# Transposed probabilities of two units at a time, in the scores' banks

## The chip, the cores and the metric

The kernel runs on one core of one Trainium2 chip. Its time is device microseconds of one execution; the median of three runs before the change is 811.45 us (808.33 to 813.88). The engines are TensorE (PE; its weight loads are listed as PEld), VectorE (DVE), ScalarE (ACT), GpSimd (POOL) and SyncE (SP).

## The reference

A decoder block in fp32 on 64 sequences of 64 tokens of width 128: self-attention, cross-attention to a context of 64 x 64 tokens, and a mixture of eight experts of which each token takes two. The change lies in the cross-attention, cut here to what is computed:

```python
q = jnp.einsum('bsd,hde->bhse', queries, Wq)     # 16 heads of 64
k = jnp.einsum('bsd,hde->bhse', keys, Wk)
v = jnp.einsum('bsd,hde->bhse', values, Wv)
scores = jnp.einsum('bhqe,bhke->bhqk', q, k) / jnp.sqrt(jnp.float32(HD))
scores = jnp.where(tril, scores, NEG_INF)
attn = jax.nn.softmax(scores, axis=-1)
out = jnp.einsum('bhqk,bhke->bhqe', attn, v)
return out.transpose(0, 2, 1, 3).reshape(B, S, H * HD) @ Wo
...
x = x + _L0_attn_ref(_layernorm(x), ...)
x = x + _L0_xattn_ref(ctx_1024, _layernorm(x), ctx_1024, ...)
x = x + _L0_ffn_ref(_layernorm(x), ...)          # top 2 of 8 experts by softmax of the gate
```

## The kernel before, in words

The program has four stages in a row: self-attention, cross-attention with the routing of tokens to experts, the experts, and the sum of each token's two results. Only the second is touched. It works in 16 steps of four sequences (256 tokens, two tiles of 128). Each engine has its own program, a list of instructions written out by hand; engines meet only at semaphores. All engines run the same loop over steps `s`, and in each step four slots `u` = 0 to 3; `n = 4 * s + u` numbers the units. A unit is eight of the 16 heads for one tile of 128 tokens, 128 x 512 scores. Slots 0 and 1 belong to the first tile, 2 and 3 to the second; the two units of one tile are a pair. `live(i, n)` says whether the thing with number i exists, so the first steps fill the pipeline and three steps behind the last one drain it.

What a step does for different steps at once:

- Fills for step s+1: in each slot TensorE makes two heads' pairs of q and of k (L944 to L946, six products each) and a part of v (L953 to L955), from split operands, in banks p0 and p1; ScalarE copies them out (L720, L727, L742).
- Scores for step s: in slots 0 and 2 TensorE makes the scores of both units of the pair in 64x64 tiles (L1000) into banks st0 and st1 and adds the causal mask by two products with the identity (L1007). VectorE takes the maximum of a unit (L791) and subtracts it into `low` (L794, counted by `lowered`); ScalarE takes the exponential (L736); VectorE sums (L778), inverts (L780) and multiplies (L783, counted by `normalised`) into `probs`. VectorE's order in an even slot is: normalise the unit before, add the residual, maximum and subtraction of this unit, then the routing; in an odd slot: maximum and subtraction first, then normalise the unit before.
- Values: a unit's probabilities are transposed by TensorE with four products (L976) into bank pt, copied by ScalarE to `pT` (L716, `p_copied`) and multiplied by v in 64x64 tiles (L987) into banks o0 and o1. Unit n-2 is transposed in slot n, and unit n-3 has its values in slot n: each slot has one transpose and one value burst, ahead of the scores where there are scores. In even slots ScalarE copies both o banks to `oT` (L711), and in odd slots TensorE multiplies a tile's `oT` by wo (L1045, eight products of two passes) into bank m; VectorE adds it to x (L804).
- Routing, two and three steps behind: layer norm (L872, L891, L819), transposes (L1033) and logits (L1053) in bank m, to which VectorE adds a bias in slot 3 (L879, `sorted`), the top two (L835 to L847, which ends with the mask), two small products that count tokens per expert (L1015, L1016) into bank st0 in slot 1, and their evaluation on VectorE (L854 to L868). GpSimd sends the rows to memory. The layer norm of the next steps' x, its transposes (L1024) and their split (L883) are in slot 0 too.

All eight PSUM banks are in use: st0, st1, p0, p1, o0, o1, pt, m. TensorE's waits around the change: the last of four transposes in an even slot waits until both score banks are free (`lowered`), and in slot 2 until VectorE has read the counts out of st0 (`placing`). The output projection in slot 3 waits for `sorted`, as it writes bank m. VectorE's multiplication L783 of unit n-1 waits for `p_transposed` of n-2.

## Time and profile before

| what | value |
|---|---|
| median of three runs | 811.45 us (808.33 to 813.88) |
| the profiled execution | 811.86 us, of which the span is 810.0 us |
| busy over the span | TensorE 666.4 us (82%), VectorE 573.5 (71%), ScalarE 449.7 (56%), GpSimd 261.6 (32%) |
| cross-attention and routing | about 230 to 633 us; first scores at 249.8 |
| TensorE's clock over the run | 0.932 of 2.4 GHz, 1.00 through most of this stage |
| last chain | input transfers of the final sum, 1.3% of the span |

The profile is of one execution. Its times are counted from the start of the span. The busy share of TensorE says that it works, not that it is at its peak; which engine the others wait for is read from the waits.

### The profile page before, as it was taken

To read this page: it belongs to the slowest core of one execution; us is meant where nothing else is said; L and a number is where in the kernel's file an instruction comes from. 1 tells how busy PE (TensorE), PEld (TensorE's weight loads), DVE (VectorE), ACT (ScalarE), POOL (GpSimd) and SP (SyncE) were. 2 spreads that over 40 slices of the span, in tenths; PEclk is the share of its full clock that TensorE was granted. 3 is DMA by queue.
4 is the path that set the end of the run, shared out by engine and by line. 5 is a ranking of instruction groups with operands and counts; after the bars stand their busy time and mean duration, and the time that the engine had idled before them with its cause. 6 is when DMAs were issued, how large, how long until landed. Compare 5 with 4: busy or idle time off the path is not lost. (4 is left out here: it accounts for less than half of the span.)

```text
span 810.0 us, 25063 instructions
## 1 busy us (share of the span) xinstructions
PE 666.4 (82%) x8867; PEld 588.9 (73%) x8867; DVE 573.5 (71%) x1642; ACT 449.7 (56%) x990; POOL 261.6 (32%) x354
## 2 busy tenths in 40 slices
PE   3788888888649999999999999999661499999930
PEld 2666666667438888888888888888550499999930
DVE  4677877876555777888888888977744367777715
ACT  3465655655326766666666666666420377777720
POOL 3122122122021112333333333332224057777640
PEclk9799999999859999999999999999985599999975
DMA  8101001001124000000000000000004122222109
GB/s 269 36 15 28 20 19 26 19 19 27 29 68 206 9 9 16 21 18 20 20 20 20 20 20 20 13 14 15 16 14 86 47 72 75 72 73 70 53 8 311
DMA packets 45433, 39.11 MB, mean 48 GB/s; under 512 B 14768, under 2 KB 41009, under 8 KB 45120
## 3 DMA queue, kind: packets, MB, share of 16 engines
q1 hardware_dynamic: 34704, 26.86, 11.6%
q0 software_dynamic: 4544, 8.47, 3.4%
q10 hardware_dynamic: 6128, 3.02, 1.4%
q8 instruction: 35, 0.57, 0.3%
q14 instruction: 22, 0.18, 0.1%
HBM read 24.48 MB, written 14.76 MB: 48 GB/s over the span
## 5 line engine op out<-in xcount | busy, mean ns | idle before, releaser
L1132 POOL DMA_INDIRECT results_by_token<-ex_y,ex_dest x78 | 79.8, 1023 | 25.3 <-issue 22.9
L1243 PE MATMUL ex_o<-ex_w_now,ex_hT 128*128 128x128 f32 x624 | 75.7, 275 | 0.0
L791 DVE TENSOR_REDUCE ca_neg_max<-ca_st 128x8 f32<-128x512 f32 x64 | 43.3, 677 | 44.3 <-PE ca_st L1007 26.1
L1243 PEld LDWEIGHTS ex_o<-ex_w_now,ex_hT 128*128 128x128 f32 x624 | 72.9, 192 | 0.0
L676 POOL DMA_INDIRECT rows_by_expert<-ro_rows,ro_place_u x64 | 63.6, 994 | 22.6 <-issue 22.3
L365 DVE TENSOR_REDUCE sa_z<-sa_ps_s 128x8 f32<-128x512 f32 x64 | 43.3, 676 | 38.9 <-PE sa_ps_s L463 37.9
L1045 PE MATMUL ca_m<-ca_wo,ca_oT 128*128 128x128 f32 x512 | 65.4, 283 | 2.3 <-DVE ro_logits L879 2.3
L1232 PE MATMUL ex_h<-ex_xT_hi,ex_w_now 128*128 128x256 f32 x312 | 63.2, 300 | 1.7 <-DVE ex_xT_lo L1204 1.7
L1156 ACT ACTIVATE ex_hT<-ex_h,ex_b_now 128x256 f32<-128x256 f32 x156 | 61.7, 473 | 5.0 <-PE ex_h L1232 4.5
L1045 PEld LDWEIGHTS ca_m<-ca_wo,ca_oT 128*128 128x128 f32 x512 | 62.4, 198 | 2.5 <-issue 2.5
L720 ACT COPY ca_q<-ca_p 128x512 f32<-128x512 f32 x64 | 37.6, 588 | 47.0 <-PE ca_p L946 46.9
L742 ACT COPY ca_v<-ca_p 128x512 f32<-128x512 f32 x64 | 37.4, 584 | 39.6 <-PE ca_p L955 39.3
L274 ACT ACTIVATE sa_probs<-sa_ps_st 128x512 f32<-128x512 f32 x64 | 38.5, 602 | 25.3 <-PE sa_ps_st L525 24.3
L1232 PEld LDWEIGHTS ex_h<-ex_xT_hi,ex_w_now 128*128 128x128 f32 x312 | 50.1, 199 | 2.0 <-DVE ex_w_now L1201 2.0
L778 DVE TENSOR_REDUCE ca_sums<-ca_raised 128x8 f32<-128x512 f32 x64 | 43.5, 680 | 10.3 <-ACT ca_raised L736 9.7
L711 ACT COPY ca_oT<-ca_o 128x512 f32<-128x512 f32 x64 | 34.4, 589 | 29.4 <-PE ca_o L987 28.8
L976 PE MATMUL ca_pt<-ident,ca_probs 128*128 128x128 f32 x256 | 41.2, 275 | 10.2 <-DVE ro_place L855 6.6
L783 DVE TENSOR_TENSOR ca_probs<-ca_raised,ca_recip 128x512 f32<-128x512 f32 x64 | 45.8, 715 | 2.9
L230 POOL TENSOR_TENSOR sa_var_eps<-sa_mean_var,sa_eps 128x2 f32<-128x2 f32 x16 | 3.1, 194 | 138.4 <-DVE sa_mean_var L374 129.9
L976 PEld LDWEIGHTS ca_pt<-ident,ca_probs 128*128 128x128 f32 x256 | 31.3, 140 | 20.5 <-DVE ro_place L855 7.4
L794 DVE TENSOR_TENSOR ca_low<-ca_st,ca_neg_max 128x512 f32<-128x512 f32 x64 | 44.3, 691 | 2.2
L1232 PE MATMUL ex_h<-ex_xT_lo,ex_w_now 128*128 128x256 f32 x156 | 45.1, 289 | 0.0
(198 smaller groups left out, 2022.9 us busy)
## 6 DMA issues: line engine op xcount, KB each, us to landing
ex_rows<-rows_by_expert SPq DMA_DIRECT2D x39, 130.0 KB, 2.2
w<-in_ff_w SPq DMA_DIRECT2D x2, 2048.0 KB, 9.9
co_both<-results_by_token SPq DMA_DIRECT2D x8, 512.0 KB, 8.1
ca_keys<-in_ctxT SPq DMA_DIRECT2D x16, 128.0 KB, 2.1
out_x<-x_sb ACTq DMA_DIRECT2D x8, 256.0 KB, 6.2
results_by_token<-ex_y,ex_dest POOLq DMA_INDIRECT x78
sa_scratch_even<-sa_att SPq DMA_DIRECT2D x32, 32.0 KB, 1.6
sa_attT<-sa_scratch_even SPq DMA_DIRECT2D x8, 128.0 KB, 2.1
```

What stands on the lines that cost most here:

```text
L365: nc.vector.tensor_reduce(z[:, b % 2, :, MAX_ROW:MAX_ROW + G1], ps_s[:, :].rearrange("p (a g k) -> p a g k", a=2, g=G1), axis=AX.X, op=ALU ...
L676: nc.gpsimd.indirect_dma_start(rows_dram, at, out_rows[:, 1 - par, t, k, :], None)\
L778: nc.vector.tensor_reduce(sums[:, :], raised[:, old, :, :], axis=AX.X, op=ALU.add).then_inc(S["summed"], 1)
L783: tt(probs[:, old, :, :], raised[:, old, :, :], recip[:, :].unsqueeze(2).broadcast_to([P, HALF, SEQ]), ALU.mult)\
L791: nc.vector.tensor_reduce(neg_max[:, u % 2, :], scores, axis=AX.X, op=ALU.max, negate=True)\
L794: tt(low[:, u % 2, :, :], scores, neg_max[:, u % 2, :].unsqueeze(2).broadcast_to([P, HALF, SEQ]), ALU.add)\
L976: ins = nc.tensor.transpose(ps_pt[:, a * P:(a + 1) * P], probs[:, r, 2 * a:2 * a + 2, :].rearrange("p b k -> p (b k)"), ident[:, :])
L1045: ins = nc.tensor.matmul(ps_m[:, 0:P], oT[:, t, c // 2, c % 2, :, :].rearrange("p b q -> p (b q)"), wo[:, c, :], start=(c == 0), stop=(c = ...
L1132: nc.gpsimd.indirect_dma_start(result_dram, at, y[:, q, h, :], None, bounds_check=TOPK * BATCH * SEQ - 1, oob_is_err=False)\
L1156: nc.scalar.activation(hT[:, par, c, :], ps_h[c][:, 0:ROWS], ACT.Gelu_apprx_tanh, bias=b1_now[:, par, c:c + 1]).then_inc(S["gelu"], 1)
L1232: ins = nc.tensor.matmul(ps_h[c][:, 0:ROWS], left, right[:, par, :], start=left is hi and right is xT_hi, stop=right is xT_lo)
L1243: ins = nc.tensor.matmul(ps_o[q][:, h * P:(h + 1) * P], hT[:, q, c, h * P:(h + 1) * P], w2_now[:, (slot - 1) % SLOTS, c, :], start=(c == 0 ...
```

## The change

The probabilities of both units of a pair are transposed together, in the odd slots, between the fills of k and the output projection. They go to banks st0 and st1, once both units of the pair just scored are out of them. ScalarE copies both banks in that slot, behind the exponential. `probs` has four buffers in place of two. Both units' values stand together ahead of the scores in the even slots, in one burst of 64x64 tiles. The routing's counts get the bank that the transposes had. The waits move accordingly: TensorE waits in odd slots, ahead of the value fill, for both copies, for the copies of `oT`, for the score banks and for the fills' copies. VectorE's wait for `p_transposed` keeps its number.

```diff
-    probs, pT = f32("probs", 2, HALF, SEQ), f32("pT", 2, 4, P)
+    probs, pT = f32("probs", 4, HALF, SEQ), f32("pT", 2, 4, P)
-    ps_pt, ps_m = pb("pt"), pb("m")
+    ps_counts, ps_m = pb("counts"), pb("m")
@@ scalar, slot @@
-                if live(n - 2, 4 * STEPS):
-                    wait(act, S["p_transposed"], n - 1)
-                    wait(act, S["pv_product"], n - 3)
-                    nc.scalar.copy(pT[:, u % 2, :, :].rearrange("p a n -> p (a n)"), ps_pt[:, :]).then_inc(S["p_copied"], 1)
...
+                if u % 2 and live(n - 3, 4 * STEPS):
+
+                    wait(act, S["p_transposed"], n - 1)
+                    wait(act, S["pv_product"], n - 3)
+                    for r in range(2):
+                        nc.scalar.copy(pT[:, r, :, :].rearrange("p a n -> p (a n)"), ps_st[r][:, :]).then_inc(S["p_copied"], 1)
@@ vector, slot @@
                         wait(dve, S["inverted"], n)
                         wait(dve, S["p_transposed"], n - 2)
-                        tt(probs[:, old, :, :], raised[:, old, :, :], ...
+                        tt(probs[:, (u - 1) % 4, :, :], raised[:, old, :, :], ...
...
-                    nums = ps_st[0][:, 0:2 * TPS * E].rearrange("p (w t e) -> p w t e", w=2, t=TPS)
+                    nums = ps_counts[:, 0:2 * TPS * E].rearrange("p (w t e) -> p w t e", w=2, t=TPS)
@@ tensor, slot @@
-                if r == 0 and live(n, 4 * STEPS):
-                    wait(pe, S["filled"], 12 * (s + 1) - 1)
-                    if not live(n - 2, 4 * STEPS):
-                        wait(pe, S["lowered"], n)
-                if live(n - 3, 4 * STEPS):
-                    wait(pe, S["p_copied"], n - 2)
-                    if r == 1:
-                        wait(pe, S["o_copied"], n - 3)
-                if live(n - 2, 4 * STEPS):
-                    wait(pe, S["normalised"], n - 1)
-                    wait(pe, S["p_copied"], n - 2)
-                    for a in range(4):
-                        if a == 3 and r == 0 and live(n, 4 * STEPS):
-                            wait(pe, S["lowered"], n)
-                            if u == 2:
-                                wait(pe, R["placing"], 6 * (s - 3) + 3)
-                        ins = nc.tensor.transpose(ps_pt[:, a * P:(a + 1) * P],
-                                                  probs[:, r, 2 * a:2 * a + 2, :].rearrange("p b k -> p (b k)"), ident[:, :])
-                    ins.then_inc(S["p_transposed"], 1)
-                if live(n - 3, 4 * STEPS):
-                    owner, tile, old = ((1 - par, 0), (1 - par, 1), (1 - par, 1), (par, 0))[u] + (1 - r,)
-                    for a in range(4):
-                        ... (values of one unit)
-                    ins.then_inc(S["pv_product"], 1)
+                if r == 0 and live(n - 4, 4 * STEPS):
+                    owner, tile = ((1 - par, 0), (1 - par, 1))[t]
+                    for old in range(2):
+                        for a in range(4):
+                            ... (values of one unit)
+                        ins.then_inc(S["pv_product"], 1)
                 (scores and masks, unchanged)
@@ counts @@
-                    wait(pe, S["lowered"], cap(n, 4 * STEPS))
-                    nc.tensor.matmul(ps_st[0][:, 0:TPS * E], tri[:, :], by_expert, start=True, stop=True)
+                    nc.tensor.matmul(ps_counts[:, 0:TPS * E], tri[:, :], by_expert, start=True, stop=True)
...
                 (fills of q and k, transposes of x, unchanged)
+                if r == 1 and live(n - 3, 4 * STEPS):
+
+                    wait(pe, S["normalised"], n - 1)
+                    wait(pe, S["lowered"], cap(n + 1, 4 * STEPS))
+                    for i in range(2):
+                        for a in range(4):
+                            ins = nc.tensor.transpose(ps_st[i][:, a * P:(a + 1) * P],
+                                                      probs[:, (u - 3 + i) % 4, 2 * a:2 * a + 2, :].rearrange("p b k -> p (b k)"),
+                                                      ident[:, :])
+                        ins.then_inc(S["p_transposed"], 1)
                 (output projection, unchanged)
+                if r == 1 and live(n - 3, 4 * STEPS):
+                    wait(pe, S["p_copied"], n - 1)
+                    wait(pe, S["o_copied"], n - 3)
+                if r == 1 and live(n + 1, 4 * STEPS):
+                    wait(pe, S["lowered"], n + 1)
+                    wait(pe, S["filled"], 12 * (s + 1 + u // 3) - 1)
                 if live(s + 1, STEPS):
                     v_fill(s, par, u)
```

## Rows read from the trace of the kernel before

**Rows 1.** Windows: us, busy of PE, PEld, DVE, ACT, POOL (instructions), PEclk, DMA share, GB/s

```profile
300.00:600.00 300.00, 284.40 (x5052) 251.88 (x5050) 243.03 (x817) 188.21 (x369) 98.52 (x143) 0.99 0.06 17
...
575.00:580.00 5.00, 2.50 (x40) 2.01 (x42) 4.66 (x20) 0.63 (x1) 0.88 (x2) 1.00 0.02 3
580.00:585.00 5.00, 4.54 (x104) 3.55 (x96) 3.81 (x10) 2.44 (x5) 3.25 (x5) 0.66 0.08 27
```

**Rows 2.** Line L1015 from 310 to 560 us: durations, first and last start

```profile
L1015 PE MATMUL ca_st<-ro_mask,ro_tri x12: 182/183/183, 312.6 to 553.2; 128*128 128x16 bf16 x12
```

**Rows 3.** Waits from 290 to 600 us: total us, times, longest us

```profile
DVE ca_neg_max L791 <- PE ca_st L1007: 17.9, 9, 2.1
...
PE ca_pt L976 <- DVE ro_place L855: 6.6, 13, 0.9
```

**Rows 4.** Timeline of PE, 400 to 425 us: start us, length us, instruction, count

```profile
405.32 0.33 PE L976 MATMUL ca_pt<-ident,ca_probs 128*128 128x128 f32 x1 [0.43 <-DVE ro_place L855]
...
406.09 1.11 PE L1000 MATMUL ca_st<-ca_k,ca_q 64*64 64x64 f32 x64
...
410.80 0.60 PE L976 MATMUL ca_pt<-ident,ca_probs 128*128 128x128 f32 x4
411.33 0.69 PE L987 MATMUL ca_o<-ca_pT,ca_v 64*64 64x64 f32 x32
411.95 0.39 PE L944 MATMUL ca_p<-ca_xT_hi,ca_wq_hi 128*128 128x256 f32 x1
412.17 0.28 PE L945 MATMUL ca_p<-ca_xT_hi,ca_wq_lo 128*128 128x256 f32 x1
412.29 0.28 PE L946 MATMUL ca_p<-ca_xT_lo,ca_wq_hi 128*128 128x256 f32 x1
...
413.49 1.95 PE L1045 MATMUL ca_m<-ca_wo,ca_oT 128*128 128x128 f32 x16
...
415.97 0.60 PE L976 MATMUL ca_pt<-ident,ca_probs 128*128 128x128 f32 x4
...
417.02 1.11 PE L1000 MATMUL ca_st<-ca_k,ca_q 64*64 64x64 f32 x64
...
420.99 0.60 PE L976 MATMUL ca_pt<-ident,ca_probs 128*128 128x128 f32 x4
```

**Rows 5.** Timeline, 394.9 to 402.8 us: the first scores of the turn before

```profile
395.21 1.11 PE L1000 MATMUL ca_st<-ca_k,ca_q 64*64 64x64 f32 x64
```

**Rows 6.** Timeline of DVE, 400 to 425 us

```profile
401.50 0.69 DVE L794 TENSOR_TENSOR ca_low<-ca_st,ca_neg_max 128x512 f32<-128x512 f32 x1
...
405.09 0.17 DVE L855 TENSOR_TENSOR ro_place<-ro_filled,ca_st 128x16 f32<-128x16 f32 x1
...
408.57 0.69 DVE L791 TENSOR_REDUCE ca_neg_max<-ca_st 128x8 f32<-128x512 f32 x1 [0.20 <-DVE ca_stats L807]
...
410.75 0.69 DVE L794 TENSOR_TENSOR ca_low<-ca_st,ca_neg_max 128x512 f32<-128x512 f32 x1
...
412.31 0.69 DVE L783 TENSOR_TENSOR ca_probs<-ca_raised,ca_recip 128x512 f32<-128x512 f32 x1
412.92 0.17 DVE L879 TENSOR_TENSOR ro_logits<-ca_m,ro_bg 128x16 f32<-128x16 f32 x1
...
418.92 0.69 DVE L791 TENSOR_REDUCE ca_neg_max<-ca_st 128x8 f32<-128x512 f32 x1 [2.15 <-PE ca_st L1007]
...
423.44 0.69 DVE L794 TENSOR_TENSOR ca_low<-ca_st,ca_neg_max 128x512 f32<-128x512 f32 x1
```

**Rows 7.** Timeline of ACT, 400 to 425 us: a copy of two banks

```profile
417.34 1.07 ACT L711 COPY ca_oT<-ca_o 128x512 f32<-128x512 f32 x2
```

**Rows 8.** Timeline, 243 to 267 us: ahead of the first scores

```profile
249.00 0.42 PE L953 MATMUL ca_p<-ca_wv_hi,ca_ctx_hi 128*128 128x512 f32 x1
249.20 0.59 ACT L727 COPY ca_k<-ca_p 128x512 f32<-128x512 f32 x1 [0.33 <-PE ca_p L946]
```

**Rows 9.** Timeline, 582 to 612 us: a projection in the drain

```profile
593.68 3.38 PE L1045 MATMUL ca_m<-ca_wo,ca_oT 128*128 128x128 f32 x16
```

More of the change, by code:

```diff
@@ L782, in normalise @@
                         wait(dve, S["p_transposed"], n - 2)
-                        tt(probs[:, old, :, :], raised[:, old, :, :], recip[:, :].unsqueeze(2).broadcast_to([P, HALF, SEQ]), ALU.mult)\
+                        tt(probs[:, (u - 1) % 4, :, :], raised[:, old, :, :], recip[:, :].unsqueeze(2).broadcast_to([P, HALF, SEQ]), ALU.mult)\
                           .then_inc(S["normalised"], 1)
@@ L979, in slot @@
-                if live(n - 3, 4 * STEPS):
-                    owner, tile, old = ((1 - par, 0), (1 - par, 1), (1 - par, 1), (par, 0))[u] + (1 - r,)
-                    for a in range(4):
-                        for h1 in range(2):
-                            h = 4 * a + 2 * h1 + old
-                            for b in range(2):
-                                keys_of = slice(64 * b, 64 * b + 64)
-                                ins = nc.tensor.matmul(ps_o[b][64 * h1:64 * h1 + 64, (2 * a + old) * SEQ:(2 * a + old + 1) * SEQ],
-                                                       v_all[keys_of, owner, tile, HD2 * h:HD2 * h + HD2],
-                                                       pT[keys_of, old, a, 64 * h1:64 * h1 + 64], start=True, stop=True,
-                                                       tile_position=(64 * b, 64 * h1), skip_group_check=True)
-                    ins.then_inc(S["pv_product"], 1)
+                if r == 0 and live(n - 4, 4 * STEPS):
+                    owner, tile = ((1 - par, 0), (1 - par, 1))[t]
+                    for old in range(2):
+                        for a in range(4):
+                            for h1 in range(2):
+                                h = 4 * a + 2 * h1 + old
+                                for b in range(2):
+                                    keys_of = slice(64 * b, 64 * b + 64)
+                                    ins = nc.tensor.matmul(ps_o[b][64 * h1:64 * h1 + 64, (2 * a + old) * SEQ:(2 * a + old + 1) * SEQ],
+                                                           v_all[keys_of, owner, tile, HD2 * h:HD2 * h + HD2],
+                                                           pT[keys_of, old, a, 64 * h1:64 * h1 + 64], start=True, stop=True,
+                                                           tile_position=(64 * b, 64 * h1), skip_group_check=True)
+                        ins.then_inc(S["pv_product"], 1)
@@ L1012, in slot @@
                     wait(pe, R["mask"], s - 2)
-                    wait(pe, S["lowered"], cap(n, 4 * STEPS))
                     by_expert = taken[:, :, :].rearrange("p t e -> p (t e)")
-                    nc.tensor.matmul(ps_st[0][:, 0:TPS * E], tri[:, :], by_expert, start=True, stop=True)
-                    nc.tensor.matmul(ps_st[0][:, TPS * E:2 * TPS * E], ones[:, :], by_expert, start=True, stop=True)\
+                    nc.tensor.matmul(ps_counts[:, 0:TPS * E], tri[:, :], by_expert, start=True, stop=True)
+                    nc.tensor.matmul(ps_counts[:, TPS * E:2 * TPS * E], ones[:, :], by_expert, start=True, stop=True)\
                       .then_inc(R["counted"], 1)
```

## The prediction, made before the changed kernel ran

> **What bounds the kernel now.** I read the busy time by stage first, then the waits of the cross-attention stage, then one turn of it on TensorE and on VectorE. The stage in which every changed line lies takes the stretch from 250 to 618 us, and in it TensorE is busy 284 of 300 us, VectorE 243 [rows 1]. One turn (four slots, two pairs of units) lasts (553.2 - 312.6) / 11 = 21.87 us, between twelve records of the same count product [rows 2]. VectorE waits once a turn, some 2.1 us, for the scores; TensorE waits for VectorE only before the last transpose of slot 2, until the routing has read its counts out of bank st0: 6.6 us over 13 turns [rows 3]. So the turn is TensorE's own work end to end, with VectorE only 2.1 us behind. That small reserve is what the new order spends.
>
> **The price of TensorE's pieces** [rows 4]. Four transposes last 0.60 us to the end of the last and take 0.53 of the queue, of which 0.09 is the change to 64x64 tiles: 0.87 for eight in a row (0.60 less 0.27 for the last one's own length, over three: 0.11 each). A value burst is (417.02 - 415.97) - 0.53 = 0.52. Behind a value burst that ends in 128x128 work the same pair costs 411.95 - 410.80 = 1.15, and the first fill product takes 0.22 where the next takes 0.12. An excursion into 64x64 tiles therefore costs 0.09 + 0.10 + 0.10 = 0.3 us. The fills of q and k: 413.49 - 411.95 - 0.10 = 1.44. Output projection and value fill: 415.97 - 413.49 = 2.48. A pair of value bursts with its change of tiles: 2 x 0.52 + 0.09 = 1.13.
>
> **What goes.** Two excursions a turn, 0.6 us. The wait for the routing's counts: the first half of the turn is 21.87 - 10.93 = 10.94 (scores at 406.09 and 417.02), and the pieces in it are 3.97 + 0.53 + 0.62 + 0.07 + 1.54 + 2.48 + 1.05 = 10.26 (value fill's end, pair, counts, fills, projection, pair), so that wait with its restart takes 0.68 of it.
>
> **What comes, first wait: the transposes need both scores' banks.** They stood in a bank of their own; now slot 1 transposes only when both units of the pair just scored have been lowered. In VectorE's order that is late: maximum and subtraction of unit 0, then all the routing of slot 0, then unit 1. From the first score product to the end of the second subtraction it is 402.19 - 395.21 = 6.98 us in one turn, 424.13 - 417.02 = 7.11 in the next, 7.05 on the mean [rows 5, 6]. TensorE would be there at 3.97 (420.99 - 417.02) + 0.07 for the counts + 1.44 = 5.48 [rows 4]. It waits about 1.6 us (some of it already ahead of the counts, whose mask VectorE also makes; the end is the same). VectorE's end to TensorE's start is 0.06 (405.26 to 405.32) [rows 4, 6]. Behind the waiting transposes stand output projection, value fill, both value bursts and the next scores, and so VectorE itself. First half: 7.05 + 0.06 + 0.87 + 2.48 + 1.13 = 11.59, against 10.94: +0.65.
>
> The Trainium skill (Perfetto Trace Analysis, Matmuls) wants independent matmul groups rotated through different PSUM banks, so that one group's evacuation overlaps the next group. This change gives a bank of its own to 32 columns of counts and takes one from the transposes; by that rule it loses, by the excursions alone it would win; the rows side with the rule in slot 1.
>
> **Second wait, in a circle.** VectorE still waits, before it multiplies the probabilities of unit 2 in slot 3, for the transpose of unit 0 (that line is not changed, although there are four buffers now). Till now that was done in slot 2. Now it is done behind the fills of slot 3. Counted from the scores of slot 2: the slot's own work 410.80 - 406.09 = 4.71, fills 1.44, so transposes at 6.15; the first four end at 6.75. VectorE would be at the multiplication at 5.6 (scores to maximum 1.9 from 417.02 to 418.92, and 412.31 - 408.57 = 3.74 from there): it stalls 1.2 us, starts at 6.81, and then adds the logits' bias, 0.61 later, 0.17 long [rows 6]: 7.59. The output projection in slot 3 writes bank m and so waits for just that. TensorE is through its eight transposes at 7.02 and starts at 7.65: 0.63 lost. Second half: 7.65 + 2.48 + 1.13 = 11.26 against 10.93: +0.33. VectorE's stall itself is inside its reserve. The same circle in slot 1 costs nothing: the multiplication starts 412.31 - 411.44 = 0.87 behind the end of the subtraction, and the first four transposes end 0.06 + 0.60 = 0.66 behind it. That is 0.2 us of cover; were it gone, VectorE, which has no idle time from there to slot 2's maximum, would pass the lack on.
>
> **Third wait, for the two copies**, ahead of the value fill: two bank copies by ScalarE take 1.07 [rows 7]; 0.2 behind the transposes, ready 1.3 behind them, while the output projection lasts 1.7. Costed at nothing; if that cover went it would be tenths a half turn. In slot 3 of turn 0 there is no projection yet: 0.9 us there. The fourth, for the fills' copies, bites once, before turn 0: the value fill (started at 249.00) has to wait for the copy of k that ends at 249.79 [rows 8]: +0.8.
>
> **The sum.** Turns 3 to 13: 11 x (0.65 + 0.33) = +10.8. The others are estimates by the same pieces. Turn 14: +0.9. Turn 2, with little routing yet ahead of the second subtraction: +0.5. Turn 1, without routing and so with both banks free in time: only the two excursions, -0.6. Start and turn 0: 0.8 + 0.3 = +1.1. Together +12.7 up to the last turn. In the drain the order is kinder: before the last projections a transpose, a copy and a value burst stood one behind the other twice, now once. By the order of the code the projection at 593.68 starts some 2.5 us earlier against the last scores; and it took 3.38 us at the lower clock where the same 16 products take 1.95 [rows 4, 9]. I bound the drain by -2.4 (the lower clock stays) and -5.6 (all at 2.4 GHz) and take -4. Net +8.7 us on the profiled run's 811.86: 820.5. The median of the runs is 811.45, so this is +1.1%. The rest of the kernel (self-attention before, experts and combination behind) is touched by nothing and shifts as a block.
>
> **Rivals.**
> (a) *Only the first wait bites* (the bias add or the projection has more room than I read). Second half 6.15 + 0.87 + 2.48 + 1.13 = 10.63, -0.30; turns 3 to 13 +3.9, all others +0.7, drain -4: 812.5. For it: the second wait is a chain of four steps, each some tenths. Against: each of them stands in code and rows. Chance 0.17.
> (b) *The other side: TensorE stays the bound.* Place: slot 1's transposes. It decides where the second subtraction ends by 5.5 us behind the scores instead of 7.05, and the multiplication in slot 3 need not wait. Then a turn is 3.97 + 0.07 + 1.44 + 0.87 + 2.48 + 1.13 = 9.96 plus 10.63: 20.6, or -1.3 in 12 turns, with -0.6 + 1.1 - 4 for the rest: 793. The Trainium skill (TensorEngine Tiling, Key Properties) says that a change of tiling mode drains TensorE, and this case prices what fewer of them give. Against: both turns shown have the late subtraction, and VectorE has no idle time in that leg. Chance 0.08.
> (c) *The clock.* With 1.6 us of waiting in slot 1 and 0.6 in slot 3 the granted clock could fall to 1.2 GHz. From 575 to 580 us TensorE was busy 2.50 of 5 us, and the next 5 us ran at 0.66 [rows 1]; slot 1's waits, broken only by two fills, are as dense as that. One fall costs some 1.4 us (3.38 against 1.95). One in every other turn gives 829, one in each 838. Chance 0.12; against: the waits of 0.6 in 13 turns never cost it.
>
> **Numbers.** Main case 0.63, with 816 to 825 as its own range (leg 6.98 or 7.11 is 1 us over the turns, the drain 1.6 each way, the second wait 2). A change of 1% (8.1 us) is about what a measurement can tell from none. The main case lies just over that line (819.6): I give it 0.42 slower and 0.21 the same. Slower 0.42 + 0.12 and 0.02 of (a), same 0.21 + 0.14 and 0.01, faster 0.07 + 0.01. The range goes from (a) to the clock's milder form: 811 to 828.
>
> **What would show it.** First subtraction of slot 1 to first transpose: 0.1 us, and a line "PE transposes, waited for VectorE's subtraction" of some 0.8 us a turn, another of similar size for the mask; the multiplication L783 waiting on the transposes by about 1.2 us once a turn; the projection L1045 waiting on the bias add by 0.6; the count product's period 22.85 instead of 21.87; and the experts starting about 9 us later. A period under 21.9 with TensorE free of waits says (b); the period at 22.2 with no wait of L1045 says (a); a clock under 0.95 in the stage says (c). If the drain gave nothing, the total would be 824.

## The result and the profile after

The changed kernel takes 828.08 us (median of four runs, 827.74 to 828.37), the kernel before 809.89 on the same chip: a ratio of 1.0231, 95% interval 1.0205 to 1.0257. It is slower, as forecast, but by about twice as much: 820.5 us (+1.1%) was predicted, and 828.08 (+2.3%) lies just above the range of 811 to 828. The profiled run took 827.74 us, span 825.9, against 811.86 and 810.0 before; the sums below compare these two. The experiments were measured in several sessions, each beside the kernel before, whose medians there lie between 807.17 and 808.43 us; every ratio is to the kernel before of the same session.

The profile of the kernel after, busy time by window (columns as in [rows 1]):

```profile
300.00:603.00 303.00, 275.45 (x4864) 242.18 (x4863) 226.12 (x777) 181.80 (x356) 94.28 (x135) 0.99 0.05 16
```

TensorE is busy 275 of 303 us, where it was busy 284 of 300 [rows 1], and its granted clock is still 0.99. These windows don't hold the same turns. Turns 3 to 13 (turns are counted from 0, each from the scores of slot 0 to the next scores of slot 0) take 257.20 us with 236.55 of TensorE's work in them; before, they took 240.61 with 234.77, at a granted clock of 1.00 both times. So 16.6 us came with 1.8 us more busy time: TensorE hardly works longer, it waits. What for is told by the waits from 290 to 610 us (total us, times, longest us):

```profile
DVE ca_neg_max L792 <- PE ca_st L990: 44.0, 23, 3.2
...
DVE ca_probs L784 <- PE ca_st L1023: 16.9, 14, 1.3
...
PE ca_counts L997 <- DVE ro_mask L848: 10.0, 13, 2.9
...
PE ca_st L1023 <- DVE ca_low L795: 9.3, 14, 1.9
PE ca_m L1037 <- DVE ro_logits L880: 8.8, 14, 1.1
```

Before, TensorE had one such row that came in every turn, 6.6 us [rows 3]. Now it has three with 28.1 us, each met about once a turn. VectorE's row for the scores reads 44.0 us instead of 17.9, but a part of these waits stands in another row, with "issue" in place of the scores (12.5 us in 6 waits before, 5.3 in 2 after). With both rows it is 49.3 us in 25 waits instead of 30.4 in 15. Neither engine is the bound of the turn any more: each waits for the other in its part of it. One turn on TensorE (start us, length us, instruction, count; in brackets the idle time before it and what ended it):

```profile
426.89 1.11 PE L983 MATMUL ca_st<-ca_k,ca_q 64*64 64x64 f32 x64
...
431.62 0.18 PE L997 MATMUL ca_counts<-ro_mask,ro_tri 128*128 128x16 bf16 x1 [0.61 <-DVE ro_mask L848]
...
434.06 1.09 PE L1023 MATMUL ca_st<-ident,ca_probs 128*128 128x128 f32 x8 [0.58 <-DVE ca_low L795]
434.98 1.95 PE L1037 MATMUL ca_m<-ca_wo,ca_oT 128*128 128x128 f32 x16
...
437.56 1.16 PE L970 MATMUL ca_o<-ca_pT,ca_v 64*64 64x64 f32 x64
438.54 1.39 PE L983 MATMUL ca_st<-ca_k,ca_q 64*64 64x64 f32 x64
439.86 0.72 PE L990 MATMUL ca_st<-ca_later_keys,ca_ident_r 128*128 128x512 f32 x2
...
444.95 1.04 PE L1023 MATMUL ca_st<-ident,ca_probs 128*128 128x128 f32 x8
446.49 2.05 PE L1037 MATMUL ca_m<-ca_wo,ca_oT 128*128 128x128 f32 x16 [0.50 <-DVE ro_logits L880]
...
450.15 1.05 PE L983 MATMUL ca_st<-ca_k,ca_q 64*64 64x64 f32 x60
```

The first half (slots 0 and 1) is 438.54 - 426.89 = 11.65 us, the second 450.15 - 438.54 = 11.61. The transposes of slot 1 wait for VectorE. Those of slot 3 don't, but the projection behind them does. And one line was not in the forecast: the 64 score products of slot 2 take 1.39 us (439.86 - 438.54 = 1.32 to the masks behind them), where those of slot 0 take 1.11 (1.04 to the masks). The same turn on VectorE:

```profile
433.31 0.69 DVE L795 TENSOR_TENSOR ca_low<-ca_st,ca_neg_max 128x512 f32<-128x512 f32 x1
...
444.19 0.20 DVE L781 RECIPROCAL ca_recip<-ca_sums 128x8 f32<-128x8 f32 x1
445.66 0.69 DVE L784 TENSOR_TENSOR ca_probs<-ca_raised,ca_recip 128x512 f32<-128x512 f32 x1 [1.26 <-PE ca_st L1023]
446.27 0.17 DVE L880 TENSOR_TENSOR ro_logits<-ca_m,ro_bg 128x16 f32<-128x16 f32 x1
```

The subtraction in the first line ends at 434.00, 7.11 behind the scores, and the transposes start at 434.06. The multiplication L784 stands ready behind the reciprocal and waits 1.26 us for the transposes. The bias add behind it ends at 446.44, and the projection starts at 446.49.

**The account.** Time up to the scores of turn 15, after less before, with the forecast in brackets: start and turn 0 +0.97 (+1.1), turn 1 +0.13 (-0.6), turn 2 +0.68 (+0.5), turns 3 to 13 +16.6 (+10.8), turn 14 +1.10 (+0.9); together +19.5 (+12.7). The drain gives back 3.0 (4) up to the first transpose of the experts, which starts at 652.60 us instead of 636.15; another 0.6 us, which no step had, is given back behind it. Over turns 3 to 13 the first halves sum to 127.2 us, where 11 x 11.59 = 127.5 was forecast. The second halves sum to 129.9, where 11 x 11.26 = 123.9 was. So 6.1 of the missing 7.2 us lie in the second halves: 11.6 instead of 11.26 in most turns, and 12.39, 12.67 and 12.10 in turns 4, 5 and 12.

### The profile page after: what moved, and what is told of

Same layout as the page of the kernel before. It is cut to its first block and busy times, and to the rows that moved or that the text cites. A ratio compares the mean times of both kernels' runs of the same rounds, so it can differ in the third digit from the quotient of the medians.

```text
span 825.9 us, 24954 instructions
## 1 busy us (share of the span) xinstructions
PE 665.4 (81%) x8867; PEld 584.0 (71%) x8867; DVE 564.8 (68%) x1642; ACT 449.9 (54%) x990; POOL 263.3 (32%) x354
## 5 line engine op out<-in xcount | busy, mean ns | idle before, releaser
L1037 PE MATMUL ca_m<-ca_wo,ca_oT 128*128 128x128 f32 x512 | 65.3, 282 | 9.1 <-DVE ro_logits L880 9.1
L1037 PEld LDWEIGHTS ca_m<-ca_wo,ca_oT 128*128 128x128 f32 x512 | 61.3, 196 | 12.3 <-issue 7.7
L784 DVE TENSOR_TENSOR ca_probs<-ca_raised,ca_recip 128x512 f32<-128x512 f32 x64 | 45.5, 711 | 21.2 <-PE ca_st L1023 18.8
L1230 PEld LDWEIGHTS ex_h<-ex_xT_hi,ex_w_now 128*128 128x128 f32 x312 | 49.3, 196 | 1.9 <-DVE ex_w_now L1199 1.9
L662 POOL TENSOR_TENSOR ro_var_eps<-ro_mean_var,ca_eps 128x2 f32<-128x2 f32 x16 | 3.1, 194 | 143.4 <-DVE ro_mean_var L892 143.4
L711 ACT COPY ca_oT<-ca_o 128x512 f32<-128x512 f32 x64 | 34.4, 589 | 17.9 <-PE ca_o L970 16.9
L731 ACT ACTIVATE ca_raised<-ca_low 128x512 f32<-128x512 f32 x64 | 40.6, 635 | 6.4 <-DVE ca_low L795 6.4
```

The costliest lines, as they stand in the source:

```text
L731: nc.scalar.activation(raised[:, u % 2, :, :].rearrange("p a k -> p (a k)"), low[:, u % 2, :, :].rearrange("p a k -> p (a k)"), ACT.Exp).t ...
L784: tt(probs[:, (u - 1) % 4, :, :], raised[:, old, :, :], recip[:, :].unsqueeze(2).broadcast_to([P, HALF, SEQ]), ALU.mult)\
L1037: ins = nc.tensor.matmul(ps_m[:, 0:P], oT[:, t, c // 2, c % 2, :, :].rearrange("p b q -> p (b q)"), wo[:, c, :], start=(c == 0), stop=(c = ...
L1230: ins = nc.tensor.matmul(ps_h[c][:, 0:ROWS], left, right[:, par, :], start=left is hi and right is xT_hi, stop=right is xT_lo)
```

## The experiments

**The two waits, one by one.** First the circle alone. The multiplication waits for transposes that are two units older, which the four buffers allow:

```
-                        wait(dve, S["p_transposed"], n - 2)
+                        wait(dve, S["p_transposed"], n - 4)
```

> The kernel after, but VectorE's multiplication of unit n-1 waits for the transposes of unit n-5 only (four buffers of probs allow it), so the circle in slot 3 is gone. Theory of the waits: the multiplication no longer stalls 1.2 us, the output projection of slot 3 no longer waits for the bias add (0.63 to 0.67 us a turn in 13 turns), the second half of a turn falls from 11.62 to 10.95 us and the whole by 8 to 9 us, to 819 to 820. Rival, that TensorE's instruction supply is what holds the stage: with the wait gone the burst of slot 0 starts without a lead too and shows the gap that slot 2's shows (0.25 us), so that the gain is 0.4 us a turn, 823.

Measured: 815.51 us, ratio 1.0085 (1.0053 to 1.0117), against 828.08 for the kernel after. The second half fell from 11.62 to between 10.61 and 10.77, but for turns 4 and 5 with 11.3. The rows of the multiplication waiting and of the projection waiting for the bias add are gone. From a turn of it (TensorE and VectorE):

```profile
432.24 1.17 PE L983 MATMUL ca_st<-ca_k,ca_q 64*64 64x64 f32 x64
...
437.99 0.69 DVE L784 TENSOR_TENSOR ca_probs<-ca_raised,ca_recip 128x512 f32<-128x512 f32 x1
439.31 1.95 PE L1037 MATMUL ca_m<-ca_wo,ca_oT 128*128 128x128 f32 x16
```

The saving is 12.6 us where some 8.5 were expected: the circle had cost 1.0 a turn, not 0.63. A part of the difference is the score run of slot 2, which took 1.08 to 1.12 us in turns 6 to 10 instead of 1.25 to 1.32, without being touched (up to the masks; in turns 11 to 13 it is 1.20 to 1.24 again). The second half of this turn is 442.87 - 432.24 = 10.63, the figure of rival (a), which was just this: only the first wait bites.

Then the first wait alone. VectorE's choice of experts moves from slot 0 into slot 1, behind the second subtraction; the count products move behind the output projection, and the exponentials of the choice to slot 1 of ScalarE:

```
 VectorE, slot:  if u % 2: maximum()
+                if u == 1 and live(s - 3, STEPS):   # top, shifted, which, chosen, mask
                 normalise()
 TensorE, slot:  output projection
+                if u == 1 and live(s - 3, STEPS):   # wait for the mask, two count products
                 v_fill(s, par, u)
```

> The kernel after, but VectorE does the choice of experts (top two to mask) in slot 1 behind the second subtraction instead of in slot 0 ahead of it; the count products follow the output projection and ScalarE's small exponential moves to slot 1. Theory of the waits: the second subtraction ends at 5.7 us behind the scores instead of 7.05, the first half falls from 11.58 to about 10.1 us; the second half stays at 11.6 to 11.7 as VectorE's 11.5 us from the first to the third maximum now nearly bind. Twelve turns at -1.4: 811. Rival, VectorE becomes the bound and takes the gain back in slot 2: half of it, 820.

Measured: 811.17 us, ratio 1.0037 (1.0018 to 1.0057). The count products moved by themselves gain nothing (829.33 us, below), so the gain is that of the choice of experts. The first half fell from 11.58 to 10.50, since the second subtraction now ends 5.6 to 5.8 us behind the scores. It is 0.4 more than expected. The transposes start 449.91 - 443.99 = 5.92 behind the scores, where the pieces give 3.97 + 1.44 = 5.41, and the counts now lie on the path, 0.1; the 0.5 has a name in the rows of the last of these kernels, below. The second half stays at 11.5 to 11.65 in turns 6 to 11. In it VectorE now comes late from the start:

```profile
454.50 1.11 PE L983 MATMUL ca_st<-ca_k,ca_q 64*64 64x64 f32 x64
457.36 0.69 DVE L792 TENSOR_REDUCE ca_neg_max<-ca_st 128x8 f32<-128x512 f32 x1 [0.20 <-DVE ca_stats L825]
```

The third maximum starts 2.86 us behind the scores of slot 2 and waits for no scores, only for VectorE's own work: in the kernel after it started 440.61 - 438.54 = 2.07 behind them and waited 0.36. So routing moved past the first half turns up in the second. And the score run of slot 2 takes 1.04 in all turns but 4 and 5 (2.11 and 2.39): the excess is gone.

Both together:

> Both edits together. Theory of the waits: halves of 10.1 and 11.0 us, a turn of 21.1, 803 in all, and so less than the kernel before (21.87 a turn, 810). Rival, VectorE becomes the bound (its work from the first maximum to the last residual is 19.7 us and its waits for scores sit in between): a turn of 21.8, 811.

Measured: 805.52 us, ratio 0.9964 (0.9946 to 0.9983), where 803 was expected; halves 10.50 and 11.35 instead of 10.1 and 11.0, the third maximum 3.05 to 3.13 behind the scores. The bound of the second half has gone over to VectorE.

**VectorE's share of the second half.** The same with the statistics for the next x tiles moved from slot 2 to slot 3:

```
-                if u == 2 and live(s + 3, STEPS):   # bn_stats, ahead of the third maximum; bn_aggr
+                if u == 3 and live(s + 3, STEPS):   # bn_stats behind the fourth subtraction; bn_aggr
```

> The two edits together (no circle in slot 3, choice of experts behind the second subtraction) and in addition the statistics of the next x (0.6 us, and 0.15 for their aggregate) on VectorE in slot 3 behind the fourth subtraction instead of ahead of the third maximum. In the kernel with the two edits the third maximum comes 3.05 to 3.13 us behind the scores instead of 1.9, and TensorE's transposes in slot 3 wait for the fourth subtraction: halves of 10.50 and 11.36. Theory, VectorE's leg binds there: with 0.75 us less ahead of it the second half falls to 10.65, and ten turns bring 7 us: 798 to 799. Rival, GpSimd's and VectorE's exchange over the reciprocal root, now late in slot 3, stalls VectorE by 0.8 us and what follows it takes the gain back: 805.

Measured: 804.09 us, ratio 0.9946 (0.9925 to 0.9967), nearer the rival's 805 than the 798 to 799 expected. The third maximum is early again, and another wait has taken the place, in slot 3:

```profile
435.02 2.05 PE L1030 MATMUL ca_m<-ca_wo,ca_oT 128*128 128x128 f32 x16 [0.44 <-DVE ro_logits L884]
436.16 1.02 DVE L897 TENSOR_SCALAR ca_xn<-x_sb,ca_mean_var,ca_rstd 128x128 f32 x2 [1.20 <-POOL ca_rstd L685]
```

The projection waits for the bias add once more, and the normalisation of x for GpSimd. Next therefore the bias add, moved directly behind the fourth subtraction, first in the kernel after by itself:

```
                 if u % 2:
                     maximum()
+                if u == 3 and live(s - 2, STEPS):   # logits = ps_m + bg, was behind normalise()
```

> The kernel after, with one line moved: VectorE adds the logits' bias in slot 3 directly behind the fourth subtraction, ahead of the normalisation. The circle stays (the multiplication still waits for the transposes of the same slot), but the output projection no longer hangs on it. Theory, the price of the circle is only that the bias add stands behind it: the projection follows the transposes without a gap, the second half falls from 11.62 to 10.7 to 10.95 us, the whole to 815 to 820, as in the kernel without the circle (815.5). Rival, VectorE's stall of 1.2 us itself costs (it comes late to the next maximum): 822 or more.

Measured: 815.5 us, ratio 1.0099 (1.0068 to 1.013). This separates the two ends of the circle. The multiplication still waits, 0.8 us a turn, but no one waits for it: the second half is 10.8 in turns 6 to 13. The score run of slot 2 stays at 1.25 to 1.32. What cost most of the time was the bias add behind the waiting multiplication, not the multiplication's own wait.

Both waits taken away, statistics in slot 3 and the early bias add:

> The kernel with no circle, late choice of experts and statistics in slot 3 (804.1 us), and the bias add directly behind the fourth subtraction. There the projection of slot 3 waited 0.44 us for the bias add, which stood behind the statistics and the normalisation. Theory: that wait goes, with its restart 0.5 us a turn, second half 11.2 to 10.7, 799. Rival, VectorE is the bound by then (its exchange with GpSimd costs it 1.2 us in slot 3): no change, 804.

Measured: 799.96 us, ratio 0.9906 (0.9883 to 0.9929): it is 0.9% under the kernel before, a small difference but outside its interval. One turn of it on TensorE (PE) and its weight loads (PEld):

```profile
435.62 1.11 PE L983 MATMUL ca_st<-ca_k,ca_q 64*64 64x64 f32 x64
...
439.71 0.19 PEld L945 LDWEIGHTS ca_p<-ca_xT_hi,ca_wq_hi 128*128 128x128 f32 x1 [0.40 <-ACT ca_k L722]
...
440.72 0.19 PEld L945 LDWEIGHTS ca_p<-ca_ctx_hi,ca_wk_hi 128*128 128x128 f32 x1 [0.23 <-ACT ca_v L748]
...
441.53 1.03 PE L1016 MATMUL ca_st<-ident,ca_probs 128*128 128x128 f32 x8
442.40 1.95 PE L1030 MATMUL ca_m<-ca_wo,ca_oT 128*128 128x128 f32 x16
...
446.12 1.11 PE L983 MATMUL ca_st<-ca_k,ca_q 64*64 64x64 f32 x64
452.27 1.03 PE L1016 MATMUL ca_st<-ident,ca_probs 128*128 128x128 f32 x8
453.14 1.95 PE L1030 MATMUL ca_m<-ca_wo,ca_oT 128*128 128x128 f32 x16
...
456.70 1.11 PE L983 MATMUL ca_st<-ca_k,ca_q 64*64 64x64 f32 x64
```

Transposes and projections start with no wait for VectorE. The turn is 10.50 + 10.58 = 21.08 us against 21.87 [rows 2]. Rival (b) had put it at 20.6, and the rows say what holds the first half: the fills of slot 1 wait for ScalarE's copies of k and of the values out of the fills' banks (0.40 and 0.23), and the two fills last 441.53 - 439.71 = 1.82 where they lasted 1.44 [rows 4]. The transposes that used to stand between them had covered this.

The same moves were not made in the kernel before. These runs show that VectorE's order decides whether the new order loses; they don't show that the new order itself is worth 0.9%, as some of the moves might help the old one too.

**The price of an excursion.** In both kernels, the fill of q put between the value burst and the scores, so that each pair of bursts becomes two excursions into 64x64 tiles:

```
 slot, r == 0:   value burst
+                q_or_k_fill(s, par, u, 0)
                 scores
-                q_or_k_fill(s, par, u, 0)
```

> The kernel before, but in slots 0 and 2 the fill of q stands between the value burst and the scores: one excursion into 64x64 tiles more in each. It prices an excursion in the kernel in which TensorE is the bound. As the prediction had it, 0.3 us each (0.09 into the small tiles, 0.20 out of them); as the kernel after suggests, 0.2 or less, as the first fill takes 0.22 behind the counts and the logits too. The scores of slot 0 come 0.7 us later besides, and the wait for the counts in slot 2 hangs on them: +0.7. A turn +1.3 (823 to 827) or +1.1 (820 to 824).

> The kernel after, but in slots 0 and 2 the fill of q stands between the value burst and the scores, so that no run of 64x64 products is longer than 64. Theory that the gap in slot 2's scores (0.25 us, up to 1.2 in turns 4 and 5) is the supply of instructions to a run of 128 short products: the gap is gone; one excursion more per half costs 0.2 to 0.3 each. Scores come 0.7 us later behind the values, and the first subtraction with them, but the fill behind them is gone, so a half changes by the excursion, and by +0.7 where VectorE's leg from the scores is what binds (slot 1). Turn: +0.4 -0.25 + 0.7, 12 turns +10, 838. Rival, that the gap comes from a fetch or a transfer at that moment: the gap stays at that time, whatever TensorE executes, and it is 841.

Measured: 827.16 us, ratio 1.0222 (1.0178 to 1.0266), and 845.44, ratio 1.0452 (1.0413 to 1.049), where 820 to 827 and 838 (or 841) were expected. A second half of the kernel before went from 10.93 to 11.28: one excursion costs 0.35, where 0.3 was read. The first half, where the routing leg hangs on the later scores, lost 1.05; so did the first half of the kernel after, 12.6 to 12.7 instead of 11.6. An excursion ahead of the scores thus costs its own price and all that VectorE's leg then starts later. In the kernel after with the run broken, the scores of slot 2 take nearly what those of slot 0 take, 1.10 to 1.14 us to the masks against 1.09 in turns 6 to 13:

```profile
425.78 1.17 PE L985 MATMUL ca_st<-ca_k,ca_q 64*64 64x64 f32 x64
...
437.54 1.16 PE L985 MATMUL ca_st<-ca_k,ca_q 64*64 64x64 f32 x64
```

**The gap in slot 2's scores.** The 1.3 us instead of 1.04 lies late in a run of 128 products of 64x64, 64 of values and 64 of scores: in turns 6 to 13 the longest pause in it, about 0.15 us, stands just ahead of product 119 to 125. Before, the longest run was 96. First theory: a long run outruns the supply of instructions to TensorE. The kernel before with the value burst of the even slots issued twice, a run of 128 as well:

> The kernel before, but in slots 0 and 2 TensorE issues the value burst twice (the second writes the same values again), so that 128 short products stand in a row there as in the kernel after, with everything else unchanged. Theory of the supply (a run of 128 short products outruns what feeds TensorE): the scores behind it take more than their 1.04 us, by some 0.2 in at least one slot of the later turns and by 0.5 to 1.2 us in turns 4 and 5, where the loop's instructions are fetched for the first time. By length alone 2 x 0.52 us a turn, 16 turns: 17 us, 825; with the gaps 828 to 830. Rival, that the gap belongs to the kernel after alone (its waits and the order of its other engines): 1.04 us everywhere, 825.

Measured: 837.6 us, ratio 1.0366 (1.032 to 1.0412), against 825 to 830 expected. The runs did stall, up to 2.3 us for the scores, but not alike: some of 128 took 1.04. Another thing came in, seen in the DMA traffic from 380 to 540 us (queue, transfers, MB, share):

```profile
q8 instruction: 29, 0.48, 1.2%
```

This queue brings instructions in blocks of 16 KB. In the kernels before and after it is idle from about 375 to 545 us, while the same turns repeat; with 64 more products a turn it is at work in every turn. The run therefore says nothing clean about length alone, but it shows what such a transfer does when it falls into a run of short products. The kernel after has it too, in turn 5, with a transfer at 367.4 us:

```profile
367.82 0.98 PE L983 MATMUL ca_st<-ca_k,ca_q 64*64 64x64 f32 x53
369.74 0.45 PE L983 MATMUL ca_st<-ca_k,ca_q 64*64 64x64 f32 x11 [0.94 <-issue]
```

"issue" says that TensorE waited for nothing but its own instructions. This hole opens 1.4 us behind the transfer. In turn 4 (a transfer at 342.9) the same run has a hole of 0.26, 2.4 us behind it. The long score runs of turns 4 and 5 stand in the other kernels with the new order too, with such a transfer just ahead of each (1.76 and 1.75 us without the circle, 1.88 and 2.08 in the fastest kernel). That is a coincidence in time; no run separated it. From turn 6 to 13 there is no such transfer inside a run, and the 0.25 remain.

Second theory: the stream of instructions starts too late behind the wait for the two copies. ScalarE copies each bank as soon as its own four transposes are through:

```
+                    wait(act, S["pv_product"], n - 3)
                     for r in range(2):
+                        wait(act, S["p_transposed"], n - 2 + r)
                         nc.scalar.copy(...)
```

> The kernel after, but ScalarE copies the first bank as soon as its four transposes are done and not only when all eight are. In slot 1 the second copy ends some 0.4 us earlier, and TensorE's sequencer, which stands before the value fill until then, begins 0.4 us earlier to hand over the 266 instructions up to the masks. The output projection still covers it, so no wait of TensorE itself goes. Theory of the lead: the scores of slot 2 take 1.04 to 1.1 us instead of 1.24 to 1.31 in turns 6 to 13, 0.2 us a turn, 2 us in all: 826. Rival, the gap has nothing to do with when the sequencer starts: 1.24 to 1.31 as before, 828.

Measured: 828.5 us, ratio 1.026 (1.023 to 1.029): no gain.

```profile
433.05 1.09 PE L1023 MATMUL ca_st<-ident,ca_probs 128*128 128x128 f32 x8 [0.58 <-DVE ca_low L795]
433.80 1.07 ACT L738 COPY ca_pT<-ca_st 128x512 f32<-128x512 f32 x2
...
437.54 1.38 PE L983 MATMUL ca_st<-ca_k,ca_q 64*64 64x64 f32 x64
```

The copies start 0.75 behind the transposes instead of 1.12 (435.18 - 434.06), and the gap is as it was. Only turns 4 and 5 got shorter, 11.67 and 11.75 instead of 12.40 and 12.67. The theory falls.

Third: where the choice of experts was moved, the gap went. Which of their moves did it? The kernel after with the two count products alone moved, once behind both fills and once behind the output projection:

```
-                if u == 1 ...: wait(pe, R["mask"], s - 2); two count products    # ahead of the fills
+                (the same, ahead of the transposes of slot 1)                     # first kernel
+                (the same, behind the output projection of slot 1)                # second kernel
```

> The kernel after, with the two count products of slot 1 issued behind both fills instead of ahead of them. TensorE then comes to them at 5.4 us behind the scores, when the mask (4.7) is there: its wait of 0.6 for the mask joins the wait for the second subtraction (7.1) as one of about 1.5, and the first half stays at 11.5 to 11.7. Open is why the 64 score products of slot 2 take 1.24 to 1.32 us where those of slot 0 take 1.04. Theory A, the gap belongs to the wait for the second subtraction itself and to the hand-over that follows it: it stays, 828. Theory B, it belongs to the place of the count products and their wait, ahead of the fills (a run with them moved behind the projection, together with the routing, had no gap): scores of slot 2 at 1.04, second half about 11.35, and 825.

> The kernel after, with only the two count products moved behind the output projection of slot 1, as in the run that moved the choice of experts too; the choice itself stays in slot 0 of VectorE, so the second subtraction stays late. The products, hidden in a wait so far, now lie on TensorE's path: 0.2 us in the first half, 11.7 to 11.9; VectorE's placing waits for them some tenths. Theory A, the gap in the scores of slot 2 comes from the late subtraction: it stays at 1.24 to 1.32, and the time is 830 to 833. Theory B, it comes from what stands in TensorE's queue between the fills and the scores: the scores take 1.04, the second half 11.35, and the time is 827 to 830.

Measured: 828.31 us, ratio 1.0251 (1.0229 to 1.0274), and 829.33, ratio 1.0273 (1.0254 to 1.0292). The first leaves everything as it was, gap included:

```profile
436.37 1.10 PE L1023 MATMUL ca_st<-ident,ca_probs 128*128 128x128 f32 x8 [1.04 <-DVE ca_low L795]
...
440.86 1.38 PE L983 MATMUL ca_st<-ca_k,ca_q 64*64 64x64 f32 x64
```

In the second the gap is gone from all turns but 4 and 5, with the late subtraction still there:

```profile
434.21 1.09 PE L1016 MATMUL ca_st<-ident,ca_probs 128*128 128x128 f32 x8 [1.10 <-DVE ca_low L795]
...
436.93 0.17 PE L1037 MATMUL ca_counts<-ro_mask,ro_tri 128*128 128x16 bf16 x1
...
438.83 1.11 PE L983 MATMUL ca_st<-ca_k,ca_q 64*64 64x64 f32 x64
...
446.52 2.05 PE L1030 MATMUL ca_m<-ca_wo,ca_oT 128*128 128x128 f32 x16 [0.50 <-DVE ro_logits L880]
```

So the late subtraction by itself does not make the gap; two small products between projection and value fill are enough to remove it. Its even turns have a second half of 11.34, as good as the forecast 11.26. The odd ones have 11.93, by a thing of its own (below). And what the gap gave back, the counts took in the first half, now on the path: 11.65 to 11.80 instead of 11.52 to 11.65.

## Why the prediction was right and wrong

**Right: the place and the sign.** TensorE ceased to be the bound for the two reasons named, and each taken away gave time back. By the granted clock of 0.99 over the stage and the three waits of about 0.6, 0.6 and 0.5 us, the rivals "the clock falls" and "TensorE stays the bound" are out, and the wait of L1037, met 14 times, rules out "only the first wait".

**First wait: right to the tenth.** 11.59 forecast, 127.2 / 11 = 11.57 on the mean. The leg of 6.98 and 7.11 us [rows 5, 6] is there again as 6.98 and 7.11; the code between scores and second subtraction was not touched, so a row of before could be carried over whole. The start 0.06 behind it came too.

Here the Trainium skill (Perfetto Trace Analysis, Matmuls), by whose rule matmul groups should rotate through different PSUM banks so that evacuation overlaps, agrees with the trace: with the transposes in the scores' banks the first half went from 10.95 to 11.57 us. But with the second subtraction moved forward the banks were shared as well, and the first half took 10.50: what cost the time is how late the shared banks came free.

**Second wait: right in its links, short in its size. This is the step that failed.** All four links showed: the multiplication waits (1.26 us, 1.2 forecast), the bias add follows, the projection waits for it (0.50 beside its restart, 0.63 forecast with it), and it starts late against the scores. The term that was mis-sized is the second half, 7.65 + 2.48 + 1.13 = 11.26, or +0.33 a turn. It measured 11.62 in most turns, +0.69, and +0.88 on the mean of turns 3 to 13. In turn 8 the transposes start 444.95 - 438.54 = 6.41 behind the scores (6.15 forecast), the projection 7.95 (7.65), the next scores 11.61 (11.26). So most of the excess is there before the wait itself. The sum was built from rows in which every piece ran at its smooth length, and three pieces did not:
- the score run of slot 2, costed inside the slot's 4.71 us, took 1.24 to 1.32 us instead of 1.04 in turns 6 to 13, about 0.25 a turn;
- 0.1 of each excursion saved was to be the faster first fill product, 0.12 instead of 0.22. Behind the logits and the counts, where no small tiles stand ahead, it still takes 0.2: 443.87 - 443.43 = 0.44 for three fill products against 0.36;
- after its wait the projection takes 2.05 instead of 1.95.

Together these are some 0.45 a turn, against a measured excess of 0.35; other pieces came out 0.1 shorter. The even turns of the last kernel above, without the gap, show 11.34.

**Turns 4, 5 and 12** added 0.8, 1.05 and 0.5 us that no step had. In 4 and 5 the score run has a hole with an instruction transfer ahead of it; in turn 4 the multiplication is long too, 1.03 us. In turn 12 it takes 1.25 us instead of 0.69, and the projection waits 1.06 instead of 0.50. A GpSimd operation starts 0.01 us ahead of it there. In the kernel with the counts behind both fills the same two start in the other order in turn 12, GpSimd's is the long one, and the second half takes 11.54. The first two lines are of the kernel after, the others of that kernel:

```profile
538.25 0.72 POOL L695 TENSOR_TENSOR ca_ctx_lo<-ca_keys,ca_ctx_hi 128x256 fp32r<-128x256 f32 x1
538.26 1.25 DVE L784 TENSOR_TENSOR ca_probs<-ca_raised,ca_recip 128x512 f32<-128x512 f32 x1 [1.26 <-PE ca_st L1023]
...
540.56 0.69 DVE L784 TENSOR_TENSOR ca_probs<-ca_raised,ca_recip 128x512 f32<-128x512 f32 x1 [1.26 <-PE ca_st L1023]
540.57 1.27 POOL L695 TENSOR_TENSOR ca_ctx_lo<-ca_keys,ca_ctx_hi 128x256 fp32r<-128x256 f32 x1
```

The circle has the multiplication start at the time of GpSimd's work, so that 0.01 us decides over half a microsecond.

**Turn 1: a wrong sign.** With no routing yet it was to gain 0.6 by the excursions and it lost 0.13. The transposes of the even slots had stood between two fills, and hidden the wait for ScalarE's copy of the values. Without them the fill of k waits for it, and the fill of q for the copy of k. Such waits of the weight loads sum to 1.1 us in turn 1, where before there were none. One of them is here, in the kernel after:

```profile
272.05 0.19 PEld L945 LDWEIGHTS ca_p<-ca_ctx_hi,ca_wk_hi 128*128 128x128 f32 x1 [0.24 <-ACT ca_v L743]
```

Work was taken away that had covered a wait; the forecast counted the work and didn't ask what it covered. In the later turns that wait lies inside the larger ones; in the fastest kernel, where they are gone, it stands in every turn.

**Start: right in its sum by luck, not in its parts.** The first scores were to come 0.8 us later and turn 0 to cost 0.3; they came 0.08 later, and turn 0 cost 0.89. The fourth wait did bite. The scores now start 0.94 us behind the end of the copy of k instead of 0.05, but everything ahead of it happened to be 0.8 earlier in this execution. In turn 0 the wait for the two copies was 1.3 us, not 0.9, and the waits of turn 1 stand there too.

**Drain:** within its bounds, 3.0 given back for 4. The fast projection expected there is in the trace, 1.95 where it was 3.38 [rows 9]:

```profile
613.55 1.95 PE L1037 MATMUL ca_m<-ca_wo,ca_oT 128*128 128x128 f32 x16
```

**What stays open.** Why two count products behind the projection remove the gap in a run of values and scores that starts 0.9 us behind them. It is not the clock (1.00 granted over turns 3 to 13), not the projection's wait for the bias add (with the early bias add the gap stays), not the subtraction's lateness alone, not the start of the copies. The circle is not ruled out: with the multiplication's wait gone, the pause was missing in turns 6 to 10. The gap was seen only with the long run: with the fill of q in between it is nearly gone. That is a set of conditions, not a cause. Worked out afterwards, with the gap known the forecast would have been 820.5 + 11 x 0.25 = 823; with the slow first fill and restart as well, 0.1 a turn, 824.4; turn 1 (0.7) and turns 4, 5 and 12 (2.35) bring it to 827.5.

## What to carry to other kernels

A circle between two engines (a multiplication behind transposes, a bias add behind the multiplication, a projection behind the add) is sized by the most distant member, so look at what is queued behind the waiting instruction: moving the small bias add ahead of it took away 12.6 us, as much as removing the wait itself. A sum of pieces taken at their smooth lengths was here a lower bound, not a middle: each piece that started after a wait, or stood behind another neighbour, took about a tenth of a microsecond more, and the range should have leaned to that side. When an order is changed to save work on the bound engine, look first at what the partner engine does ahead of the new wait; here four moves on that side together turned +2.3% into -0.9%. Make the same moves in the old order before the gain is put down to the new one.

## What the runs showed of the hardware

- In two places of the kernel after, TensorE stood still for 0.26 and 0.94 us in a run of short products, 2.4 and 1.4 us behind the start of a transfer of instructions (16 KB). That one causes the other is not shown. With 64 more products a turn, such transfers came in every turn (29 in 160 us) instead of in none.
- VectorE's multiplication and GpSimd's operations held each other up. In turns 7, 9 and 11 of the kernel with the counts behind the projection, it starts 0.06 to 0.08 us behind a GpSimd operation and takes 1.21 or 1.22 us instead of 0.69, and the projection then waits 1.11 us instead of 0.50. In the even turn shown they start together, and it is the GpSimd operation that is long, 1.29 instead of 0.73:

```profile
445.69 1.29 POOL L693 TENSOR_TENSOR ca_ctx_hi<-ca_keys,ca_zeros 128x256 fp32r<-128x256 f32 x1 [0.25 <-POOL ca_rstd L685]
445.69 0.69 DVE L784 TENSOR_TENSOR ca_probs<-ca_raised,ca_recip 128x512 f32<-128x512 f32 x1 [0.88 <-PE ca_st L1016]
...
468.63 0.73 POOL L693 TENSOR_TENSOR ca_ctx_hi<-ca_keys,ca_zeros 128x256 fp32r<-128x256 f32 x1 [0.22 <-POOL ca_rstd L685]
...
468.69 1.21 DVE L784 TENSOR_TENSOR ca_probs<-ca_raised,ca_recip 128x512 f32<-128x512 f32 x1 [0.92 <-PE ca_st L1016]
```

  The Trainium skill (SBUF — State Buffer, SBUF: two separate sides) says that the two share a pair of ports under an exclusive lock, which a VectorE instruction takes when it has two inputs in SBUF and GpSimd's reads SBUF too: whichever starts first keeps it for its whole instruction, and the other blocks. The trace agrees. Both inputs of the multiplication, `raised` and `recip`, lie in SBUF; in turn 9 the multiplication ends 0.54 us behind the end of GpSimd's operation (469.36 to 469.90), and in turn 12 of the kernel after it is 0.54 again (538.97 to 539.51). Where the multiplication started first or with it, GpSimd's operation took 1.27 to 1.29 us instead of 0.73.
- An excursion from 128x128 tiles into 64x64 and back cost 0.35 us, by the difference of two kernels that differ in one (a half of 11.28 less one of 10.93).
- Waits of 0.6, 0.6 and 0.5 us in a turn of 23 us left the granted clock at 0.99.
